# The moving operand of a permutation by two long VectorE operations, and gate codes compared from PSUM

**Trace summary.** One profiled execution on the slowest core, in us unless ns is written; L12 is line 12 of the kernel. 1 busy time (PEld: TensorE's weight loads), 2 busy tenths in 40 slices (PEclk: granted clock), 3 DMA queues, 4 the chain that ended last, 5 costly groups with the idle time before them and its releaser, 6 DMA issues. The chain is left out here.

```text
span 11021.4 us, 193955 instructions
## 1 busy us (share of the span) xinstructions
PE 6592.9 (60%) x56418; PEld 5683.4 (52%) x56419; DVE 5622.1 (51%) x10761; ACT 1286.3 (12%) x2098; POOL 6872.2 (62%) x6528
## 2 busy tenths in 40 slices
PE   4334444432488888888566666666556666666565
PEld 3333333332355555566455555555446666666455
DVE  4665656513576766765311111117745555555587
ACT  0220000010000000000100000006510000000053
POOL 1777888875377777775277777770027777777500
PEclk5555555555677777777555555555558888888755
DMA  1111111121122222221133332327634444444375
GB/s 30 47 46 41 41 41 41 40 52 37 40 50 49 50 50 49 50 49 34 35 78 77 78 78 76 78 76 219 183 96 119 122 121 116 121 120 120 104 240 156
DMA packets 596240, 895.88 MB, mean 81 GB/s; under 512 B 169326, under 2 KB 231824, under 8 KB 596192
## 3 DMA queue, kind: packets, MB, share of 16 engines
q1 hardware_dynamic: 361264, 567.97, 16.5%
q0 software_dynamic: 234928, 327.28, 14.4%
HBM read 705.28 MB, written 189.42 MB: 81 GB/s over the span
## 5 line engine op out<-in xcount | busy, mean ns | idle before, releaser
L291 POOL DMA_INDIRECT gate_a_G<-gate_table,idx_now x1616 | 1694.4, 1049 | 1249.6 <-DVE idx_now L312 727.5
L291 POOL DMA_INDIRECT mean_G<-x_pad,idx_now x1616 | 1902.7, 1177 | 672.7 <-issue 481.6
L291 POOL DMA_INDIRECT attention_G<-att_table,idx_now x1616 | 1673.2, 1035 | 592.6 <-issue 502.6
L291 POOL DMA_INDIRECT edge_a_G<-edge_table,idx_now x1616 | 1538.0, 952 | 769.3 <-issue 473.2
L2025 PE MATMUL PS<-parts,gate_a_OHT 128*128 x19392 | 1442.4, 250 | 782.1 <-DVE gate_a_OHT L1979 782.1
L2025 PEld LDWEIGHTS PS<-parts,gate_a_OHT 128*128 128x128 bf16 x19392 | 1408.5, 115 | 816.8 <-issue 816.8
L344 PE MATMUL PS<-mean_G,mean_OH 128*128 128x65 f32 x3232 | 741.6, 421 | 1242.2 <-DMA mean_G<-x_pad,idx_now 1240.4
L1425 PE MATMUL PS<-attention_MSG,attention_OH 128*128 128x260 f32 x3232 | 1219.9, 554 | 363.8 <-DVE parts L1336 363.0
L344 PEld LDWEIGHTS PS<-mean_G,mean_OH 128*128 128x128 f32 x3232 | 704.5, 330 | 1292.8 <-issue 1292.8
L312 DVE COPY idx_now<-src_idx 128x8 uint32 (+1 forms) x408 | 73.5, 181 | 2403.0 <-DMA edge_a_G<-edge_table,idx_now 1287.6
L1425 PEld LDWEIGHTS PS<-attention_MSG,attention_OH 128*128 128x128 f32 x3232 | 871.6, 284 | 646.7 <-DVE parts L1336 469.0
(11 more groups left out here) (438 smaller groups left out, 8515.4 us busy)
## 6 DMA issues: line engine op xcount, KB each, us to landing
held<-gate_a_HS SPq DMA_DIRECT2D x202, 260.0 KB, 2.2
gate_b_HS<-held SPq DMA_DIRECT2D x202, 260.0 KB, 3.3
gate_a_CODES<-code_flat SPq DMA_DIRECT2D x204, 256.0 KB
attention_KEYS<-key_flat SPq DMA_DIRECT2D x203, 256.0 KB
one_hots<-mean_OHB SPq DMA_DIRECT2D x202, 256.0 KB, 2.1
edge_a_KEYS<-key_flat SPq DMA_DIRECT2D x202, 256.0 KB, 3.8
held<-edge_a_HS SPq DMA_DIRECT2D x202, 256.0 KB, 2.1
edge_b_HS<-held SPq DMA_DIRECT2D x202, 256.0 KB, 3.4
```

The costliest lines, as they stand in the source:

```text
L291: pool.indirect_dma_start(out=ring(s, u), out_offset=None, in_=table, in_offset=bass.IndirectOffsetOnAxis(ap=idx_now[:, s, u:u + 1], axis= ...
```

**Timings so far.**

| What | Number |
|---|---|
| Time, median of three runs | 10,996.78 us |
| Profiled execution: time / span | 11,023.35 us / 11,021.4 us |
| Busy: GpSimd (POOL), TensorE (PE), VectorE (DVE) | 62%, 60%, 51% |
| Line 291, gathers of `mean`, 1,616 of them | 1,177 ns each |
| Line 291, gathers of `gate_a`, 1,616 of them | 1,049 ns each |
| Line 291, gathers of `edge_a`, 1,616 of them | 952 ns each |
| Line 1979, one-hot of codes, 1,024 elements, f16 in, bf16 out | 480 ns each |
| Line 1997, sum from PSUM and SBUF, 1,024 elements, f32 | 1,225 ns each |
| Gathers in 300 us: `mean` with spreads (1200 to 1500) / `gate_a` (9300 to 9600) | 183 / 219 |
| VectorE busy in the same two stretches | 180.01 us / 156.21 us |

**Computes.**

```python
def _L0_gnn_ref(xs, src, dst):                       # layer 1: mean of the neighbours
    sums = segment_sum(xs[src], dst, N_NODES)
    counts = segment_sum(ones, dst, N_NODES)
    return sums / maximum(counts, 1.0)[:, None]
...
def _L3_gnn_ref(h, r, a, Wa_w, Wa_b, lin_w, lin_b, src, dst, etype):   # layer 4: gates
    hs, hd = h[src], h[dst]
    cat = concatenate([hd, hs], axis=-1)
    for i in range(4):
        gate_logit += where((etype == i)[:, None], cat @ r[i], 0.0)
    gate = sigmoid(gate_logit)
    att_feat = leaky_relu(cat @ Wa_w.T + Wa_b)
    a_sc = sum(att_feat * a[0], axis=-1)
    ex = exp(a_sc - segment_max(a_sc, dst)[dst])
    h_N = segment_sum(hs * (ex / segment_sum(ex, dst)[dst])[:, None] * gate, dst)
    return leaky_relu(concatenate([h, h_N], axis=-1) @ lin_w.T + lin_b)
```

**Modification.** In `spread`, the eight `scalar_tensor_tensor` of 128 elements that compare and multiply at once become one compare of 512 elements into a new tile `OHH` and one multiply of 1,024 elements into `MV`, with a wait between them. The high part of the position is kept in f16 in place of f32. In `gate_a`, the codes are loaded to one partition only, TensorE multiplies them with a row of ones into two PSUM banks, and the four compares read those banks. The tile `L` of the score moves from SBUF to a PSUM bank.

```diff
-                        for u in range(B):
-                            ins = nc.vector.scalar_tensor_tensor(
-                                MV[:, s, u], iotaF[:, 0:LB].unsqueeze(1).to_broadcast([P, 2, LB]),
-                                hi32[:, bass.ds(b * B + u, 1)],
-                                pay[:, bass.ds(b * B + u, 1), :].rearrange("p o f -> p (o f)").unsqueeze(2)
-                                .to_broadcast([P, 2, LB]), ALU.is_equal, ALU.mult)
-                        ins.then_inc(moving, 1)
+                        if not (isinstance(b, int) and b == 0):
+                            dve.wait_ge(moving, b)
+                        nc.vector.tensor_tensor(
+                            OHH[:, :, :], iotaF[:, 0:LB].unsqueeze(1).to_broadcast([P, B, LB]),
+                            hi16[:, bass.ds(b * B, B)].unsqueeze(2).to_broadcast([P, B, LB]),
+                            ALU.is_equal).then_inc(high, 1)
+                        dve.wait_ge(high, b + 1)
+                        nc.vector.tensor_tensor(
+                            MV[:, s], OHH[:, :, :].unsqueeze(2).to_broadcast([P, B, 2, LB]),
+                            pay[:, bass.ds(b * B, B), :].unsqueeze(3).to_broadcast([P, B, 2, LB]),
+                            ALU.mult).then_inc(moving, 1)
...
-            CODES = ph.sb("CODES", [P, 2, BE], F16)
+            CODES = ph.sb("CODES", [1, 2, BE], F16)
+            ones16 = ph.sb("ones16", [1, P], F16)
+            codesPS = bank(5, 2)
...
-            L = ph.sb("L", [P, B, D])
+            L = bank(4).rearrange("p (b d) -> p b d", d=D)
...
+                    def load_codes(b, s):
+                        ring_free(sp, spread_out, b)
+                        sp.dma_start(CODES[:, s, :], code_flat.rearrange("k e -> (k e)").unsqueeze(0)
+                                     [:, bass.ds(b * BE, BE)]).then_inc(keys_in[s], 16)
...
-                            ins = nc.vector.tensor_scalar(OHT[:, s, r, :], CODES[:, s, :], iotaT[:, r:r + 1],
+                            ins = nc.vector.tensor_scalar(OHT[:, s, r, :], codesPS, iotaT[:, r:r + 1],
                                                           None, ALU.is_equal)
...
-                            link(nc.vector.scalar_tensor_tensor(L[:, :], za, 0.01, za, ALU.mult, ALU.max))
-                            link(nc.vector.tensor_tensor(L[:, :], L[:, :], rows_of(vec(V_A3), B), ALU.mult))
-                            link(nc.vector.reduce_sum(score[:, bass.ds(b * B, B)], L[:, :], AX_X))
+                            link(nc.vector.scalar_tensor_tensor(L, za, 0.01, za, ALU.mult, ALU.max))
+                            link(nc.vector.tensor_tensor(L, L, rows_of(vec(V_A3), B), ALU.mult))
+                            link(nc.vector.reduce_sum(score[:, bass.ds(b * B, B)], L, AX_X))
...
+                    def spread_codes(s):
+                        for c in range(2):
+                            ins = nc.tensor.matmul(codesPS[:, c * BANK:(c + 1) * BANK], ones16[:, :],
+                                                   CODES[:, s, c * BANK:(c + 1) * BANK], start=True, stop=True)
+                        ins.then_inc(spread_out, 1)
...
                             pe.wait_ge(oht_ready, b + 1)
+                            pe.wait_ge(keys_in[1 - s], 16 * (t + 1 + s))
+                            spread_codes(1 - s)
                             ring_free(pe, z_ready, b)
```

More of the change, by code:

```diff
@@ L546, in build @@
         pay = unit(1, 2).rearrange("p (k f) -> p k f", f=2)
-        hi32 = unit(3)
+        hi16 = unit(3).bitcast(F16)[:, 0:KP]
         jump = unit(6)[:, 0:OW * GROUPS].rearrange("p (w g) -> p w g", g=GROUPS)
@@ L702, in build @@
             OHL = ph.sb("OHL", [P, 2, B, P], F16)
+            OHH = ph.sb("OHH", [P, B, LB], F16)
             MV = ph.sb("MV", [P, 2, B, 2, LB], F16)
@@ L717, in build @@
             turned, col_taken, seq = ph.sem("turned"), ph.sem("col_taken"), ph.sem("seq")
-            low, moving, placed, taken = ph.sem("low"), ph.sem("moving"), ph.sem("placed"), ph.sem("taken")
+            low, high, moving = ph.sem("low"), ph.sem("high"), ph.sem("moving")
+            placed, taken = ph.sem("placed"), ph.sem("taken")
             block_turned, rows_ready = ph.sem("block_turned"), ph.sem("rows_ready")
@@ L882, in _ @@
                     link(nc.vector.tensor_scalar(tmp2, tmp, 7, None, ALU.arith_shift_right))
-                    link(nc.vector.tensor_copy(hi32, tmp2))
+                    link(nc.vector.tensor_copy(hi16, tmp2))
                     link(nc.vector.tensor_scalar(tmp, tmp, 127, None, ALU.bitwise_and))
@@ L1936, in build @@
             seq, ones_in = ph.sem("seq"), ph.sem("ones_in")
+            spread_out, ones16_in = ph.sem("spread_out"), ph.sem("ones16_in")
             with nc.Block() as block:
@@ L1943, in _ @@
                 def _(sp):
+                    def load_codes(b, s):
+                        ring_free(sp, spread_out, b)
+                        sp.dma_start(CODES[:, s, :], code_flat.rearrange("k e -> (k e)").unsqueeze(0)
+                                     [:, bass.ds(b * BE, BE)]).then_inc(keys_in[s], 16)
                     for s in range(2):
-                        load_keys(sp, code_flat, CODES, s, s, oht_ready, keys_in)
+                        load_codes(s, s)
                     def turn(t):
@@ L1949, in turn @@
                             b = t * 2 + s
-                            load_keys(sp, code_flat, CODES, b + 2, s, oht_ready, keys_in)
+                            load_codes(b + 2, s)
                             sp.wait_ge(h_ready, b + 1)
@@ L1973, in _ @@
                     nc.vector.memset(HS[:, :, :, D:AGG], 1.0).then_inc(ones_in, 1)
+                    nc.vector.memset(ones16[:, :], 1.0).then_inc(ones16_in, 1)
                     dve.wait_ge(ones_in, 1)
@@ L1978, in one_hot_nodes @@
                         for r in range(R):
-                            ins = nc.vector.tensor_scalar(OHT[:, s, r, :], CODES[:, s, :], iotaT[:, r:r + 1],
+                            ins = nc.vector.tensor_scalar(OHT[:, s, r, :], codesPS, iotaT[:, r:r + 1],
                                                           None, ALU.is_equal)
                         ins.then_inc(oht_ready, 1)
-                    dve.wait_ge(keys_in[0], 16)
+                    dve.wait_ge(spread_out, 1)
                     one_hot_nodes(0)
@@ L1991, in turn @@
                                 dve.wait_ge(dst_done, b)
-                            dve.wait_ge(keys_in[1 - s], 16 * (t + 1 + s))
+                            dve.wait_ge(spread_out, b + 2)
                             one_hot_nodes(1 - s)
@@ L2012, in _ @@
                 def _(pe):
+                    def spread_codes(s):
[3 more added lines that the diff above has]
+                        ins.then_inc(spread_out, 1)
+                    pe.wait_ge(ones16_in, 1)
+                    pe.wait_ge(keys_in[0], 16)
+                    spread_codes(0)
                     def turn(t):
```

**Predicted.** The prediction took GpSimd's serial gathers, stretched by some VectorE operations, to pace both changed passes. From 10,997 us it subtracted 120 (gate pass) and 60 (spreads), giving about 10,815 us, range 10,700 to 10,925.

**Effect.** The kernel now needs 2.7% less time.

The changed kernel takes 10,705.5 us (10,701.0 to 10,709.6, four runs) against 11,000.0 us before (a fourth run with the three above); the ratio is 0.9728, with a 95% interval of 0.9717 to 0.974. About 294 us are gone.

A forecast was written before the change was run, and what follows sets the result against it.

The forecast's parts named there:

- GpSimd sets the pace, 8 x 1.25 us per batch at best: Both changed passes: gathers issue one after another, 0.95 us undisturbed plus 0.3 us between, so a batch needs 10.0 us.
- Gate pass, 0.6 us per batch, 120 us: Gate pass: fast compares and the product with L stop stretching gathers, saving 0.6 us per batch, 202 times.
- Slower compares stay hidden: Gate pass: compares grow from 0.48 to about 1.2 us, 2.9 us more on VectorE, busy some 5.7 of 11 us.
- Permutation, stretch from 2.9 to 2.3 us per batch, 60 us: Spreads: if each gather waits only for the one long operation it meets, 0.6 us saved per batch, 104 times.
- VectorE gains little from fewer operations: Spreads: eight short operations span 2.18 us, the compare and product replacing them about 2.0 us.
- The feared other side, long operations that hold gathers for whole chains: Spreads: 4.3 us of stretch per batch, 146 us lost; gate pass gives only 60: 11,080 us; slower had chance 0.07.

**Why the prediction was right, and which terms it mis-sized.**

The prediction said faster, 10,815 us with a range of 10,700 to 10,925; measured are 10,705.5 us, 5.5 us inside the low edge of the range. Both terms of the sum were too small, 120 and 60 us where the passes gave 163 and 144, so the direction and the mechanism were foreseen, but that the time still fell into the range was near to luck. The main cause is the one it named: both passes are paced by GpSimd, which issues 8 gathers per batch one after another, and VectorE operations with two operands in SBUF, or fast compares from SBUF, stretch the gathers that they meet (an undisturbed one takes 0.945 us, with 0.30 us to the next). The change took stretch away. In the gate pass the mean gather of 8300 to 9900 us fell from 1.051 to 0.949 us, 0.82 us per batch, 165 us in 202 batches (the pass shrank by 163). Beside the permutation it fell from 1.318 to 1.145 us, 1.38 us per batch, 144 us in 104 batches (the pass shrank by 144). With the permutation alone put back the kernel took 10,851 us.

- **GpSimd sets the pace, 8 x 1.25 us per batch at best: right.** The gate pass now runs near that floor: 2,052 us for 202 batches is 10.2 us each, and 8 x (0.945 + 0.30) is 10.0. A page of the Trainium skill, "SBUF — State Buffer", section "Who interferes with whom", says that a VectorE instruction with two SBUF inputs contends with a GpSimd instruction that reads SBUF, and that one with at most one SBUF input outside the fast two-port modes does not. The traces agree: a gather beside the four compares from PSUM, 4.85 us of them, takes 0.94 to 0.95 us, and one that meets a product of two SBUF operands ends 0.8 us after it.
- **Gate pass, 0.6 us per batch, 120 us: mechanism right, term too small by 43 us.** The prediction let the leaky maximum (the `leaky_relu` ahead of the score) and the last product go on stretching gathers. They all but ceased to: 12 of 1,259 gathers in 1,600 us were stretched, all by the leaky maximum. The reason is the phase: once no other operation delays gathers, the first gather of most batches (122 of 202) starts right after the last product, which it must wait for to reuse the rows' buffer, and the others fall beside operations that do not disturb them. With L alone back in SBUF the kernel took 10,849 us, 144 more: its product delayed one gather by 0.4 us, and so the next met the last product and was delayed too. The operations were costed one by one, but a delay moves every gather behind it.
- **Slower compares stay hidden: right.** They went from 0.48 to 1.275 us each and VectorE from 156 to 262 us busy in 300 us, and the only wait of gathers for VectorE is the one for the last product to free the rows' buffer, 29 us in 1,600 us.
- **The bytes of the codes: left out.** Loading the codes to 128 partitions again, without using them, cost 47.5 us. The landed rows were taken up 0.5 us later against the gathers, and the leaky maximum met a gather (1.10 us). A transfer of bytes that nobody uses still had a price; 32 us of it are stretched gathers, the rest is not accounted for.
- **Permutation, stretch from 2.9 to 2.3 us per batch, 60 us: the mis-sized term.** Measured is a fall from 2.98 to 1.60 (8 gathers, 1.318 and 1.145 us, less 0.945 undisturbed). The prediction assumed that each gather waits for the one long operation that it meets, which the trace after confirms, but reckoned 2.3 us for it, too much. What went is the gather of 2.93 us: 2.0 us of the 2.98 per batch were that single hold, from within the second run of eight short operations to the end of the one-hot behind it. In its place the new compare and product hold gathers for 1.3 us per batch, and the holds by the one-hot `OHL` fell from 0.9 to 0.3 us.
- **VectorE gains little from fewer operations: right.** The long pair spans 2.05 us, the eight short ones 2.18. The gain was not on VectorE.
- **The feared other side, long operations that hold gathers for whole chains: did not happen.** Long operations back to back let the waiting gather in at the end of the one that it met, and none beside the permutation took more than 1.68 us.

What of the old form cost the time is shown in part. With the eight short operations and one wait behind each run of them the kernel took 10,733 us, against 10,851 without the wait: 118 of the permutation's 145 us come back with no change of operands at all. So the count of operations is not to blame, and a gap in VectorE's chain is enough to end the long hold. Shortness is not to blame either: with eight short products in place of the long one the kernel took 10,672 us, with the same in the three-operand form 10,659 us, both faster than the change, and gathers beside them took 0.94 to 1.00 us. Which gap it is stays open. In the kernel before, all 103 gathers that began 1.2 us into the second run of a batch, with a one-hot close behind, took 2.92 to 2.94 us; at the same place in the first run, with another one-hot as close behind, all 94 took 1.00 to 1.02. In the very last run, with nothing behind it, the gather was kept out to the run's end all the same (1.80 us). So the second run holds the gather by itself, and the one-hot behind it only makes the hold longer; why the first run does not is not shown.

**What to carry to other kernels.**

Where GpSimd issues indirect DMAs back to back, look at the spread of their durations, not only at their share: a long one names the VectorE operation whose end it follows. Try to put one operand of such operations in PSUM, even at nearly three times the VectorE time, as long as VectorE stays under the batch. Count the holds in the timeline after each step, for a removed hold moves all the gathers behind it; try a wait, or shorter operations, before a rewrite.

**What the runs showed of the hardware that was not expected.**

- A held gather ended 0.81 to 0.82 us after the end of the operation that it met, for one of 1.22 us (1306.77 to 1307.58) as for one of 0.68 us (1308.51 to 1309.33). Behind the last product of the gate pass before, which the fast compares followed at once, it was 0.91 us (9300.42 to 9301.33).
- A product of 1,024 elements with two operands in SBUF stretched a gather to 1.66 us; eight products of 128 elements with the same data stretched those that began beside them by at most 0.06 us. The page "SBUF — State Buffer" of the Trainium skill, section "SBUF: two separate sides", has the one that loses the port blocked fully for the whole instruction. That agrees with the long operations; the short ones do not contradict it, for one of them ends every 0.20 us.
- A gather can be kept out past the ends of several short operations: the second run of eight in each batch held it for 2.0 us (103 of 103), the first run, of the same eight operations, for 0.06 us (94 of 94). That is more than one instruction's worth, and no run here shows why.
- A wait of VectorE for its own last operation cost 0.27 us of idle time between short operations (303.9 us before 1,293 of them, seven of each eight with a wait in front), and the run of eight took 4.7 us in place of 2.18.
